# Adding the last four expert tiles into the result in DRAM, one behind the other, after the last half chunk is stored

## The diff under test

Each row of expert_rows gets one more word, the number of its token. From tile 67 on (ADDED_FROM) DVE takes the place of ACT: it multiplies the rows by weight and gate in one operation (weigh_gated), and Pool adds the rows straight into the output in DRAM by an indirect DMA with an add. Each such DMA waits until the one before it has landed, and the first waits until the last half chunk has been stored (last_stored). Both halves of the last chunk are fetched behind tile 67, the second half first; that half is summed by DVE at step 71, ahead of the weighting of tile 69. As rows of tiles 67 to 70 are never written to choice_rows, the second half's part of it is filled with zeros at the start (none_stored), and Pool waits for that. The store of chunk 4 is issued behind these fetches.

```diff
 PAIRT = 2 * TILES
 REGION = TOKENS + P
 DUMMY = E * REGION
-ROW = C + 2
+ROW = C + 3
 NT = (2 * TOKENS + E * (P - 1)) // P
 RING = 8
 SURE_CHUNKS = 4
...
 LEVELS = len(LEVEL_TILES)
 SEGS = LEVELS * E
 COVERED = [(2 * P * n + E * (P - 1)) // P for n in LEVEL_TILES]
+ADDED_FROM = COVERED[2]
 FLAT_FROM = COVERED[0] // RING * RING + (RING if COVERED[0] % RING else 0)
 FETCH_AFTER = {62: (0,), 63: (1,), 65: (2,), 67: (3,), 69: (4,), 70: (5,)}
 YSLOTS = 4
...
                 sp.dma_start(gates1[:, b0:b1, :].rearrange("p b c -> p (b c)"),
                              gates_d[0, b0:b1].rearrange("b c -> (b c)").partition_broadcast(P))\
                     .then_inc(S(f"gates1_loaded{b0}"), 16)
-            sp.wait_ge(S("padrow_ready"), 2)
+            sp.wait_ge(S("padrow_ready"), 3)
             for k in range(RING):
                 sp.dma_start(rows_d[DUMMY + k * P:DUMMY + (k + 1) * P, :], padrow[:]).then_inc(S("dummy_stored"), 16)
+            for g in range(2):
+                for k in range(HALF, TILES):
+                    sp.dma_start(choices(NCH - 1, k, k + 1)[:, g], padrow[:, 0:C]).then_inc(S("none_stored"), 16)
             sp.dma_start(w2[:], w2_d).then_inc(S("w2_loaded"), 16)
 
 
...
             fetch(6)
             ship(2)
             ship(3)
+            landed(ADDED_FROM)
+            for h in (1, 0):
+                sp.dma_start(ych_both(NCH - 1, h * HALF, (h + 1) * HALF), choices(NCH - 1, h * HALF, (h + 1) * HALF))\
+                    .then_inc(S(f"y_half{h}"), 16)
             ship(4)
-            landed(COVERED[2])
-            sp.dma_start(ych_both(NCH - 1, 0, HALF), choices(NCH - 1, 0, HALF)).then_inc(S("y_part0"), 16)
+            sp.wait_ge(S("out_last"), 1)
+            sp.dma_start(out_rows[:, -HALF:, :], xs[:, -HALF:, :]).then_inc(S("last_stored"), 16)
             ship(5)
+            sp.wait_ge(S("out_last"), 2)
+            sp.dma_start(out_rows[:, -TILES:-HALF, :], xs[:, -TILES:-HALF, :]).then_inc(S("out_stored"), 16)
             ship(6)
-            sp.wait_ge(S("out_part"), 1)
-            sp.dma_start(out_rows[:, -TILES:-HALF, :], xs[:, -TILES:-HALF, :]).then_inc(S("out_stored"), 16)
-            landed(COVERED[3])
-            sp.dma_start(ych_both(NCH - 1, HALF, HALF + 1), choices(NCH - 1, HALF, HALF + 1)).then_inc(S("y_part1"), 16)
-            sp.wait_ge(S("out_part"), 2)
-            sp.dma_start(out_rows[:, -2:-1, :], xs[:, -2:-1, :]).then_inc(S("out_stored"), 16)
-            sp.wait_ge(S("out_stored"), 16 * (NCH + 2))
+            sp.wait_ge(S("last_stored"), 16)
+            sp.wait_ge(S("out_stored"), 16 * NCH)
+            for j in range(ADDED_FROM, NT):
+                sp.wait_ge(S(f"y_landed{j % RING}"), loads(j))
 
 
         @block.gpsimd
...
             pool.iota(pcol[:, 0:1], [[0, 1]], base=0, channel_multiplier=1, **fl).then_inc(S("tables"), 1)
             pool.iota(ids[:], [[TOKENS, 2], [CHUNK, NCH], [1, TILES]], base=0, channel_multiplier=TILES)\
                 .then_inc(S("ids_ready"), 1)
+            pool.iota(token_of[:], [[P, TOKENS // P]], base=0, channel_multiplier=1).then_inc(S("ids_ready"), 1)
             pool.memset(padrow[:], 0.0).then_inc(S("padrow_ready"), 1)
             pool.wait_ge(S("padrow_ready"), 1)
-            pool.iota(padrow[:, C:C + 1].bitcast(I32), [[0, 1]], base=NOWHERE, channel_multiplier=0)\
-                .then_inc(S("padrow_ready"), 1)
-
-            pool.wait_ge(S("ids_ready"), 1)
+            for at in (C, C + 2):
+                pool.iota(padrow[:, at:at + 1].bitcast(I32), [[0, 1]], base=NOWHERE, channel_multiplier=0)\
+                    .then_inc(S("padrow_ready"), 1)
+
+            pool.wait_ge(S("ids_ready"), 2)
             for b0 in GATED[:-1]:
                 pool.wait_ge(S(f"gates1_loaded{b0}"), 16)
 
             def address(q):
 
                 for h in range(2):
-                    m = pool.tensor_copy(hrow[:, q % 2, h, :, :, C].bitcast(I32),
-                                         ids[:, :, q * PAIRT + h * TILES:q * PAIRT + (h + 1) * TILES])
+                    tiles = slice(q * PAIRT + h * TILES, q * PAIRT + (h + 1) * TILES)
+                    pool.tensor_copy(hrow[:, q % 2, h, :, :, C].bitcast(I32), ids[:, :, tiles])
+                    m = pool.tensor_copy(hrow[:, q % 2, h, :, :, C + 2].bitcast(I32), bc(token_of[:, tiles], 1, 2))
                 m.then_inc(S("dest_ready"), 1)
 
             for n in range(0, 2 * E * F, HIGH_COLS):
...
                     pool.dma_start(w13[:, off:off + size], gate_up_d(off, off + size), accum_op=ALU.add)\
                         .then_inc(S("split_ready"), 16)
 
+            pool.wait_ge(S("none_stored"), 16 * 2 * HALF)
             address(0)
             pool.wait_ge(S("wog_ready"), len(GATED) - 1)
             address(1)
...
             with pool.Fori(HEAD // RING, NT // RING, 1) as i:
                 for b in range(RING):
                     send(i * RING + b, b)
-            for j in range(NT // RING * RING, NT):
+            for j in range(NT // RING * RING, ADDED_FROM):
                 send(j, j % RING)
+            pool.wait_ge(S("last_stored"), 16)
+            for j in range(ADDED_FROM, NT):
+                b = j % RING
+                pool.wait_ge(S("y_ready"), j + 1)
+                if j > ADDED_FROM:
+                    before_b = (j - 1) % RING
+                    pool.wait_ge(S(f"y_landed{before_b}"), loads(j - 1))
+                pool.indirect_dma_start(
+                    out_tokens, bass.IndirectOffsetOnAxis(ap=X[b][:, C + 2:C + 3].bitcast(U32), axis=0), yy[b][:], None,
+                    bounds_check=TOKENS - 1, oob_is_err=False, compute_op=ALU.add).then_inc(S(f"y_landed{b}"), 16)
 
 
         @block.tensor
...
                     modulate2(NCH - 1, src=pAttn)
                 if flat and FLAT_FROM < s <= NT:
                     take_h(s - 1, (b - 1) % RING)
-                if not flat or s >= 2:
+                if not flat or 2 <= s < ADDED_FROM + 2:
                     weigh(s - 2, (b - 2) % RING)
                 if flat and s == 3:
                     rows_last()
...
                     tile_step(i * RING + (HEAD + b), b)
             for s in range(FLAT_FROM, NT + 2):
                 tile_step(s, s % RING)
-            act.wait_ge(S("out_ready"), NCH - YSLOTS)
-            for n in range(NT - RING, NT):
-                act.wait_ge(S(f"y_landed{n % RING}"), 16 * (n // RING + 1))
-            act.dma_start(ych_both(NCH - 1, HALF + 1, TILES), choices(NCH - 1, HALF + 1, TILES)).then_inc(S("y_part2"), 16)
-            act.wait_ge(S("out_part"), 3)
-            act.dma_start(out_rows[:, -1:, :], xs[:, -1:, :]).then_inc(S("out_stored"), 16)
 
 
         @block.vector
...
                 xc = xs[:, c * TILES:(c + 1) * TILES, :]
                 dve.tensor_tensor(xc, xc, ych(c, 0), ALU.add).then_inc(S("out_ready"), 1)
 
-            def last_part(n, h, k0, k1):
-
+            def last_half(n, h):
+
+                k0, k1 = h * HALF, (h + 1) * HALF
                 y0, y1 = (ych(NCH - 1, g, k0, k1) for g in range(2))
                 xc = xs[:, (NCH - 1) * TILES + k0:(NCH - 1) * TILES + k1, :]
-                dve.wait_ge(S(f"y_part{n}"), 16)
-                dve.tensor_tensor(y0, y0, y1, ALU.add).then_inc(S("part_step"), 1)
-                dve.wait_ge(S("part_step"), n * 2 + 1)
-                dve.tensor_tensor(y0, y0, bc(gates2[:, NCH * SEQS - SEQS + h, :], 1, k1 - k0), ALU.mult)\
-                    .then_inc(S("part_step"), 1)
-                dve.wait_ge(S("part_step"), n * 2 + 2)
-                dve.tensor_tensor(xc, xc, y0, ALU.add).then_inc(S("out_part"), 1)
+                dve.wait_ge(S(f"y_half{h}"), 16)
+                dve.tensor_tensor(y0, y0, y1, ALU.add).then_inc(S("half_step"), 1)
+                dve.wait_ge(S("half_step"), n * 2 + 1)
+                dve.tensor_tensor(y0, y0, bc(gates2[:, NCH * SEQS - SEQS + h, :], 1, HALF), ALU.mult)\
+                    .then_inc(S("half_step"), 1)
+                dve.wait_ge(S("half_step"), n * 2 + 2)
+                dve.tensor_tensor(xc, xc, y0, ALU.add).then_inc(S("out_last"), 1)
+
+            def weigh_gated(j, b):
+                dve.wait_ge(S("down_ready"), j + 1)
+                dve.scalar_tensor_tensor(yy[b][:], pY, X[b][:, C + 1:C + 2], gates2[:, B - 1, :], ALU.mult, ALU.mult)\
+                    .then_inc(S("y_ready"), 1)
 
             def tile_step(s, b):
                 flat = isinstance(s, int)
                 early = flat and PLAN_AT <= s < PLAN_AT + 4
                 late = (s - FIRST_OUT) // 2 if flat and s >= FIRST_OUT else None
+                if flat and s == NT:
+                    last_half(0, 1)
                 if not flat or 0 < s < NT - 1:
                     take_x(s + 1, (b + 1) % RING, first=flat and s + 1 < 2, src=pFirstXt if flat and s < RING else pXt)
                 if early:
...
                     plan_rest((s - PLAN_AT) * 3 + 2)
                 if late is not None and (s - FIRST_OUT) % 2 == 0:
```

(15 more changed lines are left out.)

## What the kernel has to compute

```python
x = x + ga * attn(h)                     # first half of the block, x is 4096 x 128
h = layernorm(x) * (1 + cb) + sb
logits = h @ gate_w.T                    # 8 experts, the best two are taken per token
routing_weights, selected = phi_routing(logits)
out = zeros_like(h)
for e in range(E):
    y = silu(h @ w1[e].T) * (h @ w3[e].T)
    out = out + wte[:, e:e + 1] * (y @ w2[e].T)
x = x + gb * out                         # gb: one gate of 128 channels per sequence
```

## Baseline

| what | value |
|---|---|
| median of 3 runs | 366.4 us (365.38 to 367.13) |
| profiled execution, its own time | 367.52 us |
| its span | 365.7 us |
| PE busy | 311.7 us (85%) |
| DVE busy | 262.4 us (72%) |
| ACT busy | 185.2 us (51%) |
| POOL busy | 151.8 us (42%) |
| SPq, last chunk's first half: fetch issued, store issued | 351.23 us, 355.86 us |
| POOL, instruction of the last send begins | 355.98 us |
| ACTq, last store issued | 362.59 us |

### Its profile

How to read it: one execution, slowest core, us unless ns; L and a number is a source line. 1 busy time by engine, 2 the same in 40 slices (tenths; PEclk the granted TensorE clock), 3 DMA queues, 4 the chain that set the end, 5 groups by cost and what they waited for, 6 DMA issues and landing times.

```text
span 365.7 us, 7578 instructions
## 1 busy us (share of the span) xinstructions
PE 311.7 (85%) x1785; PEld 240.9 (66%) x1786; DVE 262.4 (72%) x767; ACT 185.2 (51%) x361; POOL 151.8 (42%) x186
## 2 busy tenths in 40 slices
PE   6966777696686937898999999999999999999970
PEld 3524335363343534776888888888888888888860
DVE  4588997978899997695766556665666656587671
ACT  4386798878886663435333333333333333555540
POOL 2050002057647767664667433333333333333340
PEclk9998998768988768999999999999999999999996
DMA  7699206071185114112223314311111111344942
GB/s 260 181 245 411 73 0 110 6 137 52 44 150 126 52 45 100 54 53 58 60 81 97 88 44 121 84 54 43 43 43 48 53 44 45 103 141 123 282 148 57
DMA packets 29913, 36.22 MB, mean 99 GB/s; under 512 B 4877, under 2 KB 21937, under 8 KB 29760
## 3 DMA queue, kind: packets, MB, share of 16 engines
q1 hardware_dynamic: 22416, 18.47, 19.2%
q0 software_dynamic: 6624, 16.86, 16.7%
q10 hardware_dynamic: 848, 0.60, 0.5%
HBM read 24.27 MB, written 12.09 MB: 99 GB/s over the span
## 4 chain that ended last, share of the span: by engine, by line
PE 62%; DVE 18%; ACT 8%; issue 6%; DMA 3%; POOL 1%; DVEq 0%; ACTq 0%; POOLq 0%; SPq 0%
PE bank L733 17%; PE bank L716 8%; PE bank L717 8%; PE bank L718 8%; PE bank L725 8%; PE bank L666 2%; DVE bn L1038 2%; DVE pmax L1113 2%; PE bank L641 1%; DVE arena L1130 1%; DMA wmod<-in_wmod 1%; ACT xn L829 1%; PE bank L529 1%; PE bank L623 1%; PE bank L647 1%
## 5 line engine op out<-in xcount | busy, mean ns | idle before, releaser
L487 POOL DMA_INDIRECT choice_rows<-arena,X x71 | 69.7, 981 | 112.7 <-ACT arena L982 98.2
L733 PE MATMUL bank<-w,arena 128*128 x568 | 75.6, 276 | 1.8 <-DVE xTl L1386 1.0
L982 ACT ACTIVATE arena<-bank,X 128x128 f32<-128x128 f32 x71 | 26.1, 367 | 94.1 <-PE bank L733 94.1
L733 PEld LDWEIGHTS bank<-w,arena 128*128 128x128 f32 x568 | 69.0, 192 | 3.1 <-issue 3.0
L1384 DVE CAST xTh<-bank 128x128 fp32r<-128x128 f32 x71 | 20.7, 291 | 64.7 <-PE bank L666 63.5
L716 PE MATMUL bank<-w13h,xTh 128*128 x142 | 62.2, 438 | 1.5 <-DVE xTl L1386 1.5
L718 PE MATMUL bank<-w13h,xTl 128*128 x142 | 56.0, 395 | 0.0
L717 PE MATMUL bank<-w,xTh 128*128 x142 | 56.0, 394 | 0.0
L972 ACT ACTIVATE arena<-bank 128x512 f32<-128x512 f32 x71 | 42.3, 598 | 23.4 <-PE bank L718 23.4
L1393 DVE TENSOR_TENSOR arena<-arena,bank 128x512 f32<-128x512 f32 x71 | 48.2, 679 | 2.9 <-ACT arena L972 2.5
L725 PE MATMUL bank<-ident,arena 128*128 128x128 f32 x284 | 42.8, 273 | 2.1 <-DVE arena L1399 1.9
(11 more groups left out here) (187 smaller groups left out, 476.2 us busy)
## 6 DMA issues: line engine op xcount, KB each, us to landing
X<-expert_rows SPq DMA_DIRECT2D x71, 65.0 KB, 1.9
w13h<-in_w POOLq DMA_DIRECT2D x8, 512.0 KB, 13.4
w<-in_w POOLq DMA_DIRECT2D x8, 512.0 KB, 7.5
hrow<-choice_rows SPq DMA_DIRECT2D x7, 512.0 KB, 4.9
w<-in_w SPq DMA_DIRECT2D x1, 2048.0 KB, 12.5
out<-xs SPq DMA_DIRECT2D x7, 256.0 KB, 4.8
choice_rows<-arena,X POOLq DMA_INDIRECT x71, 2.4
expert_rows<-padrow SPq DMA_DIRECT2D x16, 65.0 KB, 3.9
```

Of the source, the lines that this page charges most:

```text
L487: pool.indirect_dma_start(y_d, bass.IndirectOffsetOnAxis(ap=X[b][:, C:C + 1].bitcast(U32), axis=0), yy[b][:], None, bounds_check=2 * TOKEN ...
L733: m = pe.matmul(pY, hhT[b % 2][:, k * P:(k + 1) * P], w2[:, bass.ds(off + k * P, P)], start=k == 0, stop=k == FB - 1)
```

## Expected

The prediction took a chain of small transfers to bound the end: half landed 357.7 + four sends 11.7 + end 1.5 = 370.9 against 365.7, +5.2, plus 0.5 for the add: +5.7, 372.1 us, range 368.8 to 377.0.

## Measured

New time over old: 1.0324, so slower.

The kernel after takes 378.02 us (median of 4 runs, 377.19 to 381.03) against 366.69 us before: the ratio is 1.0324, interval 1.0273 to 1.0374. It is slower by 11.3 us. The run whose trace is read here took 377.45 us with a span of 375.7 us, against 367.52 and 365.7.

What follows compares the result with a forecast made beforehand.

Steps and rivals of the forecast that it cites:

- The close: At the program's end: the span runs 1.5 us beyond the landing of the last store or add.
- What the removed work was worth: Behind the old kernel's last send: fetch, sums and store set its end, landing near 364.2 us, span 365.7.
- The step of the chain: Each of four serial adds: 0.79 us on Pool plus 2.14 us to landing, 2.93 together, 11.7 us in all.
- a microsecond longer: Slower case at the four adds: an adding row takes a microsecond longer than a plain one, four times over.
- The half's store as the start of the chain: First add waits for the last half chunk's store: fetched near 351.2, stored from 355.9, landed at 357.7 us.
- That DVE's stall does not matter: On DVE at the end: the stall on the half's fetch delays the last products, still ready before their adds.
- That the start counts as nothing: At the kernel's start: small stores and two more Pool copies lie beside other waits, counted as nothing.
- the allowance for the add: On the sum for the four adds: 0.5 us because an add must also read the DRAM row.

Runs made afterwards that it cites:

- the parts at the start alone: Kernel before plus one-word-longer rows, token numbers, stored zeros, Pool's wait and two more copies per pair, smaller arena: 366.06 us against 365.17, ratio 1.0008.

## Afterwards

### Why the prediction was wrong, though it had the direction

It forecast 372.1 us, 5.7 us slower; the kernel after is 11.3 us slower and lies outside the range of 368.8 to 377.0.

**The main cause** is that the program ends some 8.7 us after Pool has come to its end, and that four adding DMAs, each waiting for the one before and the first for the last half chunk's store, put Pool's end off by 10 us. In the two traces the end of Pool's last instruction moves from 356.96 to 366.96 us and the span from 365.7 to 375.7 us. With the adds sent to tensors of their own (whose rows the result then lacks), so that none waits for another or for the result's store, the kernel took 368.96 us, 9.1 us less than the changed kernel. With nothing but a wait put at Pool's end in the old kernel, so that Pool arrived 5.6 us later (361.79 in place of 355.19 + 0.98 = 356.17), it took 5.7 us more.

Step by step:

- *The close: wrong, and the largest miss.* The prediction took the 1.5 us between the last store's landing and the end of the span as a close that follows whatever lands last. It was the rest of Pool's close, which had begun at 356.96 and ran under the last fetch, sums and stores. Once Pool is the last to finish, nothing hides it: from the last add's landing near 368.1 to 375.7 it is 7.6 us, 6.1 more than the 1.5.
- *What the removed work was worth: wrong.* The prediction set the old kernel's end by its last fetch, sums and store, and so charged the change only for what its chain takes beyond them. With the fetch, sums and stores of the last two token tiles left out, the old kernel took 366.83 us against 365.17, no less; its span ended 8.71 us behind Pool's last send. The change removed work that was already hidden.
- *The step of the chain: too small.* It was put at 2.93 us, from plain sends, with 0.5 us in all for the add. Measured from one add to the next: 3.89, 3.97 and 3.56 us; from the half's landing at 353.20 to the last add's landing near 368.1 it is 14.9 us against 11.7, 3.2 more. With the add taken out of the four DMAs the steps were 2.94, 3.92 and 2.99 us, and from the half's landing to the last landing it took 12.7 us. So the add accounts for some 2.2 us of the 3.2 (0.95, 0.05 and 0.57 on the three steps, 0.6 on the last DMA), where 0.5 was allowed, and 1.0 is the second step, which was that long without the add too. There the other half's store was issued just ahead; that it is the reason was not tested. The prediction had named the case of an adding row that takes longer ("a microsecond longer", four times over), and this is half of that. It is latency and not data: these tiles hold hardly any rows here. From 350 to 376 us Pool's queue moved 0.02 MB by the profile, in 576 packets, 144 for each add; a plain send of the same tiles took 32. Full tiles were not tried.
- *The half's store as the start of the chain: right, its distance partly by luck.* The first add waited for that store, as forecast. From tile 66's send to the half's landing, 357.7 - 346.89 = 10.8 us was forecast, and it took 353.20 - 342.12 = 11.1. In the trace with the add taken out, of a kernel that is the same up to there, it took 349.97 - 341.04 = 8.9: tile 66's rows landed after 2.75 us in place of 3.90, and the fetch after 2.82 in place of 3.81.
- *That DVE's stall does not matter: right.* The rows of tile 70 were ready at 355.4 us, its add began at 365.41.
- *That the start counts as nothing: right for its cost.* With the parts at the start alone the time was unchanged (ratio 1.0008). But the expert loop (the pass over the 71 tiles) of the kernel after began at 141.6 us against 146.4. No step had forecast this, and in the trace it hid 4.8 us of the miss: counted from tile 66's send, the tail grew by 14.8 us.

In the trace the terms add up: 5.2 (forecast without the allowance for the add) + 6.1 (close) + 3.2 (steps) + 0.3 (the half) - 4.8 (the early loop) = 10.0 us, the difference of the spans. The medians differ by 11.3. The direction was right because the chain is longer than what it replaces, which holds all the more as that was worth nothing.

The waits between the adds are not to be dropped. The Trainium skill says so on its page "DMA: Bandwidth & Descriptors", section "Rules for kernel authors": an accumulating DMA reads its target and writes it later, and another write to the same bytes that lands in between is lost, so one waits for the earlier DMA's semaphore. No run here tried the adds into one tensor without waits. The same page gives, in "Anatomy of one DMA — SWDGE (gpsimd) path", about 2.0 us fixed and bytes / 436e3 us for one DMA of Pool; for 64 KB that is an estimate of 2.15 us, and for these nearly empty tiles one of 2.0. Three plain ones come near it (2.14 us before, 2.09 and 2.15 with the add taken out), but the one behind the store landed after 3.08 us, and tile 66's send after 3.90 in the kernel after. The adding ones landed after 2.73 to 3.13 us.

### What to carry to other kernels

Measure the end of a program for each engine: take the end of its last instruction and see how far the span runs on, in more than one trace. An engine with a long close must get its last instruction early, and work on others that ends well within that close is free: the last fetch, sums and stores here, which ended 1.5 us before the span did. So leave work out by itself before replacing it, and see what the time gains. A DMA of Pool that has to wait for the one before costs its whole latency each time, here 3.6 to 4.0 us with the add and 2.9 to 3.9 without the add, so four small ones in a row took longer (14.9 us) than the fetch, sums and store that they replaced (6.0 us from 358.20 to 364.2).

### What the runs showed of the hardware that was not expected

**Pool's close.** From the end of Pool's last instruction to the end of the span:

| kernel | Pool's last instruction ends | span | between |
|---|---|---|---|
| before | 356.96 | 365.7 | 8.74 |
| after | 366.96 | 375.7 | 8.74 |
| before, one more plain send behind the last sum | 362.91 | 371.7 | 8.79 |
| after, writes in place of adds | 361.59 | 370.3 | 8.71 |
| after, adds without waits into tensors of their own | 355.49 | 364.2 | 8.71 |
| before, without the last two token tiles' sums and stores | 355.99 | 364.7 | 8.71 |
| before, with the parts at the start | 357.27 | 366.0 | 8.73 |

It does not hang on the add, on what lands last or on SyncE, which arrived in the old kernel 1.3 us before the end. It counts from Pool's arrival and not from its last DMA: in the old kernel with nothing but a wait put at Pool's end, the span ended 8.9 us behind that wait's release (361.79 to 370.7) and 14.5 us behind Pool's last instruction. What Pool does in this time no row shows. The Trainium skill, "Runtime: NRT & Kernel Launch", section "The ~15µs preamble/postamble breakdown", lists behind a kernel about 1.5 us of waiting for all engines, 1.5 us of semaphore resets and 2 us for the DMA rings, together an estimate of 5 us; the span here runs on for 8.7 us behind Pool's last instruction and for 1.3 us behind SyncE's arrival, and the measurement decides.

**TensorE's first products at full or at half pace.** The first eight weight products in three traces, of the kernel before, of the old one with a wait at Pool's end, and of the kernel after:

```profile
6.01 1.89 PE L536 MATMUL bank<-csilu,wmod 128*128 128x16 f32 x8 [1.51 <-DMA wmod<-in_wmod]
```

```profile
5.89 1.89 PE L537 MATMUL bank<-csilu,wmod 128*128 128x16 f32 x8 [1.39 <-DMA wmod<-in_wmod]
```

```profile
5.43 1.06 PE L562 MATMUL bank<-csilu,wmod 128*128 128x16 f32 x8 [0.93 <-DMA wmod<-in_wmod]
```

In all three traces of kernels with the change (as it is, with the add taken out, and with the adds in tensors of their own) they took 1.06 or 1.07 us, and the expert loop began at 140.5 to 142.6 us. In all five traces of kernels with the old tail they took 1.89 us, and the loop began at 145.1 to 146.4 us. PE's seven products ahead of them are the same in each (1.33 us to 4.5 us), and the granted clock of 4 to 14 us reads 1.00 in the kernel before and in the kernel after, so it does not show the difference. By the first product of the recurrence 3.9 of the 4.8 us by which the kernel after was early were there (10.2 against 14.1 us); that the slow products made them is likely but was not tested. The kernel with the parts at the start alone was among the slow ones, so it is not those; what else of the change shifts it stays open. The times of the kernels with the change also spread more (366.04 to 372.88 us in ten runs of the one without waits, against 364.64 to 367.70 in 13 runs of the kernel before), which stays open too.
